# Reordering a block-quantised FFN beside linear attention: grid passes, Abs of x, the turn of x, and weight products two ahead

### What is the reference?

```python
def fp4_quant_dequant(x):                     # blocks of 16 along the last dim
    scale = max(max|xb| / 6.0, 1e-12)
    idx = searchsorted([0.25, .75, 1.25, 1.75, 2.5, 3.5, 5.0], |xb / scale|)
    return [0, .5, 1, 1.5, 2, 3, 4, 6][idx] * sign(xb) * scale
fp4_linear = lambda x, w: einsum('bsk,nk->bsn', fp4_quant_dequant(x), fp4_quant_dequant(w))

xn = layernorm(x)
q = elu(xn @ Wq.T) + 1;  k = elu(xn @ Wk.T) + 1;  v = xn @ Wv.T      # 16 heads of 64
kv = einsum('bhnd,bhne->bhde', k, v);  k_state = k.sum(axis=2)
attn = (q @ kv) / max(q . k_state, 1e-6)
local = xp[:, :-2] * cw[:, 0] + xp[:, 1:-1] * cw[:, 1] + xp[:, 2:] * cw[:, 2] + cb   # xp: xn padded
s = (attn + local) @ Wp.T + bp
g = silu(fp4_linear(silu(fp4_linear(xn, w_gate)) * fp4_linear(xn, w_up), w_down))
out = x + s * g
```

### What was edited?

In phase 2 one function, step, takes the place of front and back: the first grid pass of the job before is issued between a job's block maxima and their scale, the first instruction of attention's division between scale and reciprocal, and the second grid pass after the job's product. Each result that VectorE itself waits for gets a semaphore of its own. ScalarE's Abs of x moves from the end of the h job before to the slot of the next one, behind the evacuations. TensorE turns x behind both halves of the projection. The sum for the bias row moves from after gate_up 2 to after gate_up 4 of the first tile. In phase 1 the same interleaving is made with layernorm's moments, block maxima run three weight jobs ahead (two before), GpSimd's products two ahead (one before) and behind the output, and x is turned one slot later.

```diff
 # phase 1, GpSimd
                 product(LEAD)
                 output(LEAD - 1)
+                product(LEAD + 1)
 ...
-                        e.wait_ge(wback, w + 1)
-                        if w + 1 < NW:
-                            product(w + 1)
                         output(w)
+                        if w + 2 < NW:
+                            product(w + 2)
 # phase 1, VectorE, one slot
-                        back(w)
+                        grid_up(w)
                     if tile_of(s - 1) is not None:
                         shift(tile_of(s - 1))
+                    if w is not None:
+                        grid_down(w)
                     if s:
-                        leave(s - 1)
-                    if w is not None and w + 2 < NW:
-                        front(w + 2)
-                    if tile_of(s) is not None:
-                        moments(tile_of(s))
+                        leave(s - 1, 0)
+                        leave(s - 1, 1)
+                    front(w + 3 if w is not None and w + 3 < NW else None, i)
 # phase 1: front(w, i)
+                    if i is not None:
+                        part(i)                  # bn_stats of both halves
+                    if w is not None:
+                        ...                      # waits for the load of w
+                        e.tensor_reduce(...).then_inc(wmost, 1)
+                    if i is not None:
+                        gather(i)                # bn_aggr
+                    if w is not None:
+                        e.wait_ge(wmost, w + 1)
+                        e.tensor_scalar(...).then_inc(wscaled, 1)
+                    if i is not None:
+                        variance(i)
+                    if w is not None:
+                        e.wait_ge(wscaled, w + 1)
+                        if w >= 2:
+                            e.wait_ge(wy, w - 1)
+                        e.reciprocal(...).then_inc(wfront, 1)
 # phase 1, turn of x on TensorE and its evacuation on ScalarE
-                    if tile_of(s - 2) is not None:
-                        turn(("x", tile_of(s - 2)))
+                    if tile_of(s - 3) is not None:
+                        turn(("x", tile_of(s - 3)))
 # phase 2, VectorE: step(n, b, rest), behind hs = hs * psH for an h job
-                s_.up(e.tensor_reduce(bsc2[...], blk3, AX.X, ALU.max, apply_absolute_value=True))
-                e.wait_ge(s_.sem, s_.n)
-                s_.up(e.tensor_scalar(bsc2[...], bsc2[...], 1.0 / 6.0, 1e-12, ALU.mult, ALU.max))
-                e.wait_ge(s_.sem, s_.n)
-                s_.up(e.reciprocal(brs2[...], bsc2[...]))
-                e.wait_ge(s_.sem, s_.n)
+                e.tensor_reduce(bsc2[...], blk3, AX.X, ALU.max,
+                                apply_absolute_value=True).then_inc(most, 1)
+                if b is not None:
+                    grid_up(b)
+                e.wait_ge(most, n + 1)
+                e.tensor_scalar(bsc2[...], ...).then_inc(scaled, 1)
+                if rest is not None:
+                    attend_max(*rest)
+                e.wait_ge(scaled, n + 1)
+                e.reciprocal(brs2[...], bsc2[...]).then_inc(recip, 1)
+                e.wait_ge(recip, n + 1)
                 e.tensor_tensor(blk3, blk3, brs2[...], ALU.mult).then_inc(prod, 1)
+                if b is not None:
+                    grid_down(b)
+                if rest is not None:
+                    attend_divide(*rest)
 # phase 2, VectorE, one tile
-                    front(n)
-                    if k == 1 and j:
-                        attend(j - 1, 2)
-                    if k or j:
-                        back(n - 1)
+                    rest = {5: (j, 0), 0: (j - 1, 1), 1: (j - 1, 2)}.get(k)
+                    step(n, n - 1 if j or k else None, rest if j or k == 5 else None)
                     if k in (1, 2) and j + 1 < NT:
-                        front(n + 1)
-                        back(n)
-                    if k == 0 and j:
-                        attend(j - 1, 1)
+                        step(n + 1, n)
 ...
-                    if k == 5:
-                        attend(j, 0)
 # phase 2, ScalarE
                     if k == 4 and j + 1 < NT:
                         evac_x(j + 1)
+                    if k in (2, 3) and j + 1 < NT:
+                        absolute(job["x", j + 1, k - 2])
                     absolute(job["h", j, k])
                     if k == 0 and j + 1 < NT:
                         norm(j + 1)
-                    if k in (1, 2) and j + 1 < NT:
-                        absolute(job["x", j + 1, k - 1])
 # phase 2, TensorE
                 turn_h(j, 1)
                 if j:
                     project(j - 1, 0)
+                    project(j - 1, 1)
+                else:
+                    bias_sum()
                 if j + 1 < NT:
                     turn_x(j + 1)
-                if j:
-                    project(j - 1, 1)
                 gate_up(j, 5)
```

More of the change, by code:

```diff
@@ L132, in build_program @@
         for s in range(NSLOT):
-            if tile_of(s - 2) is not None:
-                turns.append(("x", tile_of(s - 2)))
+            if tile_of(s - 3) is not None:
+                turns.append(("x", tile_of(s - 3)))
             if task_of(s - 1) is not None:
@@ L181, in build_program @@
             kvacc = sm1("kvacc")
+            parts = sm1("parts")
+            aggr = sm1("aggr")
+            wmost = sm1("wmost")
+            wscaled = sm1("wscaled")
+            wraised = sm1("wraised")
             wfront = sm1("wfront")
@@ L193, in build_program @@
             kvz = sm1("kvz")
-            v_seq = sm1("v_seq1")
             ev_of = {"x": x_ev, "w": w_ev}
@@ L364, in vector1, with part @@
             def vector1(e):
-                s_ = Signal(v_seq)
-                def moments(i):
+                def part(i):
                     e.wait_ge(x_in[i % 2], 16 * (i // 2 + 1))
@@ L371, in moments, with gather, variance @@
                     for h in range(2):
-                        s_.up(e.bn_stats(bn[:, i % 2, h, :], x_sb[:, i % 2, 512 * h:512 * h + 512]))
-                    e.wait_ge(s_.sem, s_.n)
-                    s_.up(e.bn_aggr(mv[:, i % 2, :], bn[:, i % 2].rearrange("p a b -> p (a b)")))
-                    e.wait_ge(s_.sem, s_.n)
+                        e.bn_stats(bn[:, i % 2, h, :], x_sb[:, i % 2, 512 * h:512 * h + 512]
+                                   ).then_inc(parts, 1)
+                def gather(i):
+                    e.wait_ge(parts, 2 * i + 2)
+                    e.bn_aggr(mv[:, i % 2, :], bn[:, i % 2].rearrange("p a b -> p (a b)")
+                              ).then_inc(aggr, 1)
+                def variance(i):
+                    e.wait_ge(aggr, i + 1)
                     e.tensor_scalar(mv[:, i % 2, 1:2], mv[:, i % 2, 1:2], EPS, None,
@@ L382, in shift, with front, grid_up @@
                                            ALU.mult, ALU.mult).then_inc(xst, 1)
[L384 to L390, removed]
-                    e.wait_ge(s_.sem, s_.n)
[L392 to L397, removed]
+                def front(w, i=None):
+                    if i is not None:
+                        part(i)
+                    if w is not None:
+                        sw = tasks[w][3]
+                        nb = sw // 16
+                        e.wait_ge(w_in[w % 4], 16 * (w // 4 + 1))
+                        e.tensor_reduce(bsc[:, w % 4, 0:nb],
+                                        ws[:, w % 4, 0:sw].rearrange("p (b k) -> p b k", k=16),
+                                        AX.X, ALU.max, apply_absolute_value=True).then_inc(wmost, 1)
+                    if i is not None:
+                        gather(i)
+                    if w is not None:
+                        e.wait_ge(wmost, w + 1)
+                        e.tensor_scalar(bsc[:, w % 4, 0:nb], bsc[:, w % 4, 0:nb], 1.0 / 6.0, 1e-12,
+                                        ALU.mult, ALU.max).then_inc(wscaled, 1)
+                    if i is not None:
[4 more added lines that the diff above has]
+                            e.wait_ge(wy, w - 1)
+                        e.reciprocal(brs[:, w % 2, 0:nb], bsc[:, w % 4, 0:nb]).then_inc(wfront, 1)
+                def grid_up(w):
                     sw = tasks[w][3]
@@ L400, in back, with grid_down, leave @@
                     e.wait_ge(wabs, w + 1)
-                    s_.up(e.scalar_tensor_tensor(y, z, FLOOR, y, ALU.max, ALU.add))
-                    e.wait_ge(s_.sem, s_.n)
+                    e.scalar_tensor_tensor(y, z, FLOOR, y, ALU.max, ALU.add).then_inc(wraised, 1)
+                def grid_down(w):
+                    sw = tasks[w][3]
+                    y, z = ws[:, w % 4, 0:sw], wz[:, 0:sw]
+                    e.wait_ge(wraised, w + 1)
                     e.scalar_tensor_tensor(y, z, FLOOR, y, ALU.max, ALU.subtract,
                                            reverse1=True).then_inc(wback, 1)
-                def leave(s):
```

(127 more changed lines are left out.)

### What does the profiler show before the change?

One profiled execution on the slowest core, in us unless ns is written; L12 is line 12 of the kernel. 1 busy time (PEld: TensorE's weight loads), 2 busy tenths in 40 slices (PEclk: granted clock), 3 DMA queues, 4 the chain that ended last, 5 costly groups with the idle time before them and its releaser, 6 DMA issues.

```text
span 1970.8 us, 33673 instructions; the slowest of 8 cores (1960.8 to 1970.8 us)
## 1 busy us (share of the span) xinstructions
PE 1692.0 (86%) x9837; PEld 852.2 (43%) x10016; DVE 1532.3 (78%) x2712; ACT 791.3 (40%) x1202; POOL 643.5 (33%) x522
## 2 busy tenths in 40 slices
PE   1688888888893699899998999889999899998998
PEld 1333343433441344444444444444444444444444
DVE  7588898888972788787887778887787877887874
ACT  3355555555551233333333333333333333333332
POOL 6345455555542122232222222223222232222322
PEclk9899899999997799999999999999999999999999
DMA  9644444344327011121111211111111112111211
GB/s 206 154 117 144 135 140 133 122 150 149 101 80 199 28 47 49 44 71 53 44 49 44 68 56 44 49 44 60 60 49 48 45 59 64 45 49 44 69 45 38
DMA packets 147764, 157.51 MB, mean 80 GB/s; under 512 B 95617, under 2 KB 116097, under 8 KB 147330
## 3 DMA queue, kind: packets, MB, share of 16 engines
q1 hardware_dynamic: 140162, 146.95, 24.6%
q0 software_dynamic: 7424, 8.40, 2.9%
HBM read 124.40 MB, written 39.32 MB: 83 GB/s over the span
## 4 chain that ended last, share of the span: by engine, by line
DVE 27%; PE 24%; issue 11%; POOL 2%; SPq 2%; DMA 2%; ACT 1%; DVEq 1%; ACTq 0%; POOLq 0%
PE psG L1029 6%; PE psH L1035 6%; DVE bsc L858 6%; PE psD L1074 5%; PE psD L1119 4%; DVE hs L873 4%; DVE hs L852 3%; DVE bsc L861 3%; DVE brs L864 3%; DVE xf L873 2%; DVE hs L875 2%; SPq L769 2%; POOL xq L804 2%; DVE hs L866 1%; DVE xf L875 1%
## 5 line engine op out<-in xcount | busy, mean ns | idle before, releaser
L804 POOL TENSOR_TENSOR hq<-hs,bsc 128x512 bf16<-128x512 f32 x192 | 189.1, 985 | 782.0 <-DVE hs L875 767.1
L1029 PE MATMUL psG<-wgT,xqT 128*128 128x512 bf16 (+1 forms) x1472 | 333.3, 365 | 7.0 <-ACT hs L962 2.2
L1035 PE MATMUL psH<-wuT,xqT 128*128 128x512 bf16 (+1 forms) x1505 | 335.6, 362 | 1.6
L1074 PE MATMUL psD<-wdT,hqT 128*128 128x512 bf16 x1375 | 324.0, 380 | 1.8
L954 ACT ACTIVATE zz<-hs 128x512 bf16<-128x512 f32 x192 | 114.0, 594 | 386.8 <-DVE hs L866 386.7
L1035 PEld LDWEIGHTS psH<-wuT,xqT 128*128 128x128 bf16 x1536 | 151.0, 98 | 155.4 <-issue 1.9
L1029 PEld LDWEIGHTS psG<-wgT,xqT 128*128 128x128 bf16 x1536 | 150.2, 100 | 156.4 <-issue 14.2
L852 DVE TENSOR_TENSOR hs<-hs,psH 128x512 f32<-128x512 f32 x192 | 123.2, 642 | 109.5 <-PE psH L1035 78.8
L309 POOL TENSOR_TENSOR ws<-ws,brs 128x1024 f32<-128x1024 f32 (+1 forms) x68 | 131.2, 1930 | 180.4 <-DVE ws L403 173.0
L1074 PEld LDWEIGHTS psD<-wdT,hqT 128*128 128x128 bf16 x1408 | 131.4, 98 | 129.5 <-issue 1.3
L1119 PE MATMUL psD<-wP,xam 128*128 128x512 bf16 x512 | 154.6, 457 | 25.8 <-ACT xam L982 25.8
(11 more groups left out here) (92 smaller groups left out, 2569.3 us busy)
## 6 DMA issues: line engine op xcount, KB each, us to landing
x_sb<-x SPq DMA_DIRECT2D x32, 512.0 KB, 4.0
xf<-x SPq DMA_DIRECT2D x32, 512.0 KB, 4.4
xres<-x SPq DMA_DIRECT2D x32, 512.0 KB, 3.5
out<-xres SPq DMA_DIRECT2D x64, 256.0 KB, 2.0
ws<-wg SPq DMA_DIRECT2D x22, 512.0 KB, 3.7
ws<-wu SPq DMA_DIRECT2D x22, 512.0 KB, 3.8
ws<-wd SPq DMA_DIRECT2D x16, 512.0 KB, 4.5
xnT_d<-xnT SPq DMA_DIRECT2D x8, 1024.0 KB, 6.7
```

Of the source, the lines that this page charges most:

```text
L804: e.tensor_tensor(dst.rearrange("p (b k) -> p b k", k=16), source(n).rearrange("p (b k) -> p b k", k=16), bsc2[:, n % 4, 0:nb].unsqueeze(2 ...
L1029: mm = e.matmul(psG[m % 2][:, 0:w], xqT[:, j % 2, kc, :], wgT[:, kc, s0:s0 + w], start=(kc == 0), stop=(kc == KC - 1))
L1035: mm = e.matmul(psH[m % 2][:, 0:w], xqT[:, j % 2, kc, :], wuT[:, kc, s0:s0 + w], start=(kc == 0), stop=(kc == KC - 1))
L1074: mm = e.matmul(psD[:, 512 * h:512 * h + 512], hqT[:, m % 4, c, :], wdT[:, gk, 512 * h:512 * h + 512], start=(gk == 0), stop=(gk == DC - 1))
```

### How long did it take before?

| | |
|---|---|
| time, median of 3 runs (lowest to highest) | 1980.08 us (1974.97 to 2081.51) |
| the profiled execution: its time, its span | 1972.53 us, 1970.8 us (core 6; cores 1960.8 to 1970.8) |
| TensorE matmul busy | 1692.0 us, 86% |
| VectorE busy | 1532.3 us, 78% |
| ScalarE, GpSimd busy | 791.3 us (40%), 643.5 us (33%) |
| mean granted TensorE clock of the cores | 0.953 to 0.958 |
| 100 to 600 us: ScalarE's Abs (L466) waits for GpSimd's product (L309) | 92.0 us, 53 times |

### What was predicted before the run?

The prediction took TensorE to bound the phase 2 tile at about 36.5 us, with VectorE's chain next at 34 to 35 us. From 1980 us it took 109 for phase 2 and 18 for phase 1: 1853 us, range 1815 to 1910.

### Faster or slower?

New time over old: 0.9375, so faster.

| | before | after |
|---|---|---|
| median (lowest to highest) | 1989.89 us (1974.97 to 2081.51, 4 runs) | 1856.46 us (1851.34 to 1886.8, 4 runs) |
| ratio after to before, 95% interval | | 0.9375 [0.9338, 0.9412] |
| profiled execution: time, span | 1972.53, 1970.8 us | 1855.89, 1854.4 us (core 1) |
| TensorE, VectorE busy | 1692.0, 1532.3 us | 1648.4, 1495.8 us |
| mean granted clock of the cores | 0.953 to 0.958 | 0.980 to 0.983 |

The ratio leaves out the disturbed executions (2081.51 us before, 1886.8 us after), so it is not the ratio of the two medians. The kernel after takes 6.25% less time.

A forecast was written before the change was run, and what follows sets the result against it.

The forecast's parts named there:

- each grid pass starts 0.18 us sooner: Phase 2, VectorE: two dependent gaps of 0.18 us go from each of 8 jobs, 2.9 us a tile.
- Abs of x behind the evacuations frees ScalarE to bring xam: Phase 2, ScalarE: xam comes earlier, which takes away TensorE's wait of 0.69 us in a tile.
- turning x behind both projections gives it 2 us: Phase 2, TensorE: with 2 us more for x, the 2.04 us wait for xq and its slow clock should vanish.
- TensorE then bounds the tile at about 36.5 us: Phase 2: VectorE's chain follows at 34 to 35 us; 3.4 us a tile counted over 32 tiles, 109 us.
- phase 1 gives 18 us: Phase 1: shorter VectorE gaps in 68 weight jobs and products two ahead sparing ScalarE its waits give 18 us.
- The clock: Phase 2, TensorE: the slow clock after the xq wait vanishes; eight projection matmuls took 3.00 us there, 1.89 before the wait.
- The other side: VectorE waits some 2 us twice a tile for Abs of x, phase 1 maxima for loads: about 2020 us; slower 0.04.

### Why the prediction came out right, and which steps of it did not

The forecast was 1853 us (1815 to 1910) and the measured time 1856.46 us. **The main cause of the gain is in phase 2: VectorE's serial chain got shorter, and ScalarE's Abs of x was taken out from between that chain and the next gate.** With phase 2's changes alone (phase 1 as before) the kernel took 1880.4 us against 1969.6 us before on the same chip: 89 of some 123 us. With the shorter chain undone it lost 47 us, with the Abs put back 61. Phase 1's changes are worth the other 33 us.

- *The step that each grid pass starts 0.18 us sooner when an independent instruction stands behind the one before it, twice a job.* Held as a size. On VectorE an instruction that read the result of a grid pass started 0.79 us behind it, one that did not 0.61 us; after the change the 512-wide passes start 0.59 to 0.62 us behind their predecessor. By the count that is 2.9 us a tile; with the interleaving alone undone the kernel was 47 us slower (ratio 0.9614 against 0.9375), 1.5 us a tile, so about half of it reached the time. The Trainium skill, VectorE: DVE Perf Modes, section "The DRAIN you can't avoid", reports that in a chain of copies a semaphore after each costs nothing extra. The measurement differs for these passes: 0.79 us with the wait and 0.61 without, and the measurement decides.
- *The step that Abs of x behind the evacuations frees ScalarE to bring xam (the operand of the output projection) earlier, 0.69 us a tile.* Right in direction, too small in size. The wait for xam fell from 24.9 us in phase 2 to 0.9. But with the Abs alone put back the kernel took 61 us more (1908.3 us): the wait for xam came back (29.6 us), and the gate of the next job (ScalarE's activation hs<-psG) waited behind the Abs too, so that VectorE stood 0.83 us twice more a tile, a wait that the prediction did not have. The interleaving makes this gap, as it takes one of two passes from behind VectorE's product: VectorE waited 11.4 us for the gate in the kernel before, 155.3 with the interleaving alone. By differences of runs, the interleaving without the moved Abs gave some 33 us, both moves without the interleaving 42, all together 89, 14 more than the sum. Of the 42 the turn's share was not separated.
- *The step that turning x behind both projections gives it 2 us, so that the 2.04 us wait vanishes.* Wrong as a cause. The wait vanished, but with the turn alone put back the time did not change measurably (ratio 0.9403 [0.9349, 0.9456] against 0.9375 [0.9338, 0.9412]). TensorE then waited 39.2 us for the turn and 0.3 us for attention, instead of 2.9 and 48.2. A wait of TensorE for VectorE's chain was moved, not removed.
- *The step that TensorE then bounds the tile at about 36.5 us, of which 3.4 us a tile, 109 us, are counted.* Mis-sized: the tile fell from 41.38 to 38.74 us, 2.64 us, and phase 2's share is 89 us. VectorE was counted at 34 to 35 us, without waits for other engines; only a general allowance of 1.1 us a tile was kept for waits that come back. Its wait for the gate grew from 11.4 to 115.4 us. The shorter tile met a queue: the load of the next x stood in SyncE's program behind the output's store, ScalarE's layernorm waited for it (44.4 us in phase 2, 8.2 before), the next gate stood behind the layernorm, and VectorE's product waited 3.5 us. With that load issued ahead of the store and nothing else changed, the kernel took 1820.3 us, 28 us less (ratio 0.9235), and the tile 37.6 us.
- *The step that phase 1 gives 18 us.* Too small: phase 1 alone put back cost 33 us, and phase 2 began 30.6 us earlier. The count had the gaps on VectorE and named ScalarE's waits for GpSimd's products without a price for them. These waits of ScalarE's Abs, 92.0 us between 100 and 600 us, are gone from the list; in their place it waits 44.7 us for VectorE's passes. GpSimd's idle time only changed its place: ahead of its products it fell from 180.4 to 1.2 us, ahead of its outputs it rose from 7.2 to 194.2. Which of phase 1's changes gave the time (products two ahead, interleaving, the later turn) was not taken apart.
- *The clock.* The forecast that the fallen clock would come back held: eight projection matmuls behind the old wait took 3.00 us and take 1.89 now, and all 512 of them together 121.0 instead of 154.6 us, 1.05 us a tile. The turn's new place was not needed for it: with the interleaving alone they took 123.4 us, with the moves alone 120.9.
- *The other side,* that VectorE would stand in front of the first pass of x and block maxima would wait for weight loads: neither came. VectorE waited 0.2 us in phase 2 for the Abs of x, and in phase 1 0.9 us for a weight load.

That the sum came so near is luck: two sizes were off against each other, phase 2 put 20 us too high and phase 1 some 15 us too low.

What stays open: with the early load the tile of 37.6 us holds 36.9 us of busy TensorE (588.6 of 600 us), and what makes up the rest was not looked for. GpSimd's final additions stretch two VectorE instructions a tile (below); no run took them away.

### What carries over to other kernels?

When a chain on one engine is reordered to fill its gaps, look at what the moved instruction used to cover. Here two passes behind a product hid Abs and gate of another engine; the reordering alone gave 33 us, and 47 once that engine's order was changed as well. Reordering the busiest engine can shift its wait for a chain to another place without any gain, as the turn of x did. And a queue with slack before a change may have none after it: list the loads that stand behind a store which depends on the chain that you shorten.

### What did the runs show of the hardware?

Stretched VectorE instructions. In the timeline of the kernel after, around GpSimd's final additions:

```profile
1211.48 1.04 DVE L877 SCALAR_TENSOR_TENSOR hs<-zz,hs 128x512 f32<-128x512 bf16 x1
...
1212.45 1.23 DVE L927 TENSOR_SCALAR bsc<-bsc 128x16 f32<-128x16 f32 x1
```

A pass that takes 0.68 us alone takes 1.04, and a scale of 128x16 that otherwise takes 0.17 us takes 1.23 and ends at 1213.68 us, right where GpSimd's two additions (1210.71 us, 2.94 us long) end. The delay goes both ways: the first addition takes 1.26 us, the second, which runs from 1211.94 us beside the end of the pass, 1.71. In the kernel before the two take 2.49 us. The group means over phase 2 say the same: all 30 scales of 128x16 average 1233 ns after, 388 before, while those of 128x32 fell from 301 to 172 ns and the first pass of the 512-wide h jobs rose from 684 to 870. Part of that last rise is a pass of 1.30 us (1236.11 us) beside GpSimd's product for xq (1235.81 us, 1.06 us long). Most of the wait changed its place, and about 0.8 us a tile came on top, since the narrow job now meets the additions. The Trainium skill, SBUF — State Buffer, section "SBUF: two separate sides", states that of a VectorE instruction in a 2-port perf mode or with two SBUF inputs and a GpSimd instruction, the one that starts first holds the shared port pair for its whole length and the other is blocked. The stretched passes, with two SBUF inputs each, and the second addition agree with it. That the scale ends 0.03 us behind GpSimd fits too; no run shows in which mode it ran.

The clock after short waits. In the kernel before TensorE waited up to twice within some 4 us a tile (1.02 and 2.04 us at 1198 us, for xam and for xq), its 512 projection matmuls took 154.6 us, and the granted clock was 0.96 between 660 and 1260 us. With the turn of x between the projections and the new VectorE order one wait is left, 1.3 us a tile and 2.2 us at most; they took 122.4 us, and the clock was 1.00. Even so it still falls now and then, here in the timeline of that kernel:

```profile
1242.56 0.86 PE L1099 MATMUL psT<-ident,xq 128*128 128x128 bf16 x8 [2.16 <-POOL xq L835]
1243.21 3.35 PE L1162 MATMUL psD<-wP,xam 128*128 128x512 bf16 x8
```

One tile earlier the same instructions took 0.61 and 1.89 us behind a wait of 1.86 us. And two waits alone do not bring it down: with the interleaving alone both are there, 1.0 and 1.6 us a tile on average, and the clock was 1.00 between 660 and 1260 us.
